# Norm and transposes of the next stage inside the expert loop, scan preparation ordered by function, bias rows in the product, x by batches

**Profiler page.** How to read it: one execution, slowest core, us unless ns; L and a number is a source line. 1 busy time by engine, 2 the same in 40 slices (tenths; PEclk the granted TensorE clock), 3 DMA queues, 4 the chain that set the end, 5 groups by cost and what they waited for, 6 DMA issues and landing times.

```text
span 3374.7 us, 46707 instructions
## 1 busy us (share of the span) xinstructions
PE 2950.0 (87%) x16728; PEld 1315.7 (39%) x16728; DVE 2407.9 (71%) x4819; ACT 1733.6 (51%) x2366; POOL 403.7 (12%) x583
## 2 busy tenths in 40 slices
PE   3799999799993788559999989999649999999995
PEld 1334444366661222223444435666422333333324
DVE  6888888255555999688888844555648888888874
ACT  1266666533224888324666663332134777777772
POOL 2011111100000233211111110000000000000001
PEclk8699999899996899778999999999867999999997
DMA  4310110000000000140111000000060111111001
GB/s 107 93 28 19 28 28 10 1 1 0 0 1 11 0 1 1 28 127 27 28 28 28 19 1 1 0 0 1 17 157 26 29 34 34 32 27 26 19 6 30
DMA packets 65389, 88.52 MB, mean 26 GB/s; under 512 B 11448, under 2 KB 41784, under 8 KB 64440
## 3 DMA queue, kind: packets, MB, share of 16 engines
q1 hardware_dynamic: 65192, 85.93, 10.3%
HBM read 59.94 MB, written 22.54 MB: 24 GB/s over the span
## 4 chain that ended last, share of the span: by engine, by line
PE 46%; DVE 6%; issue 3%; ACT 2%; SPq 2%; DMA 1%; POOL 1%; DVEq 0%; POOLq 0%; ACTq 0%
PE psum L553 11%; PE psum L678 11%; PE psum L658 10%; PE psum L854 6%; PE psum L843 3%; DVE m_max L575 1%; ACT e_t L772 1%; PE psum L549 1%; PE psum L687 1%; SPq L495 1%; DMA k_dram<-k_parts 1%; DVE q_stack L1376 1%; PE psum L269 1%; PE psum L1025 1%; DVE h_tok L237 1%
## 5 line engine op out<-in xcount | busy, mean ns | idle before, releaser
L575 DVE TENSOR_REDUCE m_max<-psum 128x4 f32<-128x512 f32 (+4 forms) x2304 | 1389.7, 654 | 260.8 <-PE psum L553 248.8
L772 ACT ACTIVATE e_t<-psum 128x1024 f32<-128x1024 f32 (+3 forms) x1280 | 1077.1, 893 | 538.2 <-PE psum L658 534.8
L553 PE MATMUL psum<-k_stack,q_stack 96*128 96x512 bf16 (+3 forms) x3328 | 812.6, 320 | 10.7 <-DVE m_max L575 6.4
L658 PE MATMUL psum<-q_stack,k_stack 120*128 120x512 bf16 (+4 forms) x2560 | 661.7, 349 | 5.8 <-ACT e_t L772 3.5
L678 PE MATMUL psum<-e_t,v_all 128*9 128x512 f32 (+3 forms) x5120 | 589.2, 532 | 12.4 <-POOL e_t L795 10.9
L553 PEld LDWEIGHTS psum<-k_stack,q_stack 96*128 96x128 bf16 x3328 | 269.2, 99 | 643.4 <-DVE m_max L575 408.3
L854 PE MATMUL psum<-h_t,k_stack 128*128 128x512 f32 x1024 | 465.3, 598 | 7.9 <-DVE e_t L942 7.9
L983 ACT ACTIVATE e_t<-psum 128x512 f32<-128x512 f32 x256 | 152.0, 597 | 496.6 <-PE psum L854 496.5
L942 DVE TENSOR_TENSOR e_t<-e_t,psum 128x512 f32<-128x512 f32 x256 | 175.1, 686 | 288.4 <-ACT e_t L983 286.8
L658 PEld LDWEIGHTS psum<-q_stack,k_stack 97*128 97x128 bf16 (+1 forms) x2560 | 232.1, 98 | 214.2 <-ACT e_t L772 37.7
L795 POOL TENSOR_SCALAR_AFFINE_SELECT e_t<-e_t 128x512 f32<-128x512 f32 x256 | 162.4, 634 | 925.6 <-ACT e_t L772 925.6
(11 more groups left out here) (176 smaller groups left out, 2103.4 us busy)
## 6 DMA issues: line engine op xcount, KB each, us to landing
q_stack<-q_dram SPq DMA_DIRECT2D x144, 192.0 KB
q_dram<-q_parts SPq DMA_DIRECT2D x120, 128.0 KB, 2.4
k_stack<-k_dram SPq DMA_DIRECT2D x48, 192.0 KB
k_stack<-k_dram SPq DMA_DIRECT2D x96, 48.0 KB
k_stack<-in_w SPq DMA_DIRECT2D x2, 2048.0 KB, 8.5
k_dram<-k_parts SPq DMA_DIRECT2D x24, 128.0 KB
q_stack<-m_t SPq DMA_DIRECT2D x128, 24.0 KB
q_stack<-in_zero_rows SPq DMA_DIRECT2D x3, 768.0 KB
```

Source lines behind the costliest of these rows:

```text
L553: ins = pe.matmul(psum[:, bank, o0:o0 + w], q_stack[0:SROWS, head, q0:q0 + P], k_stack[0:SROWS, k_head, k0:k0 + w], start=not diagonal, st ...
L575: dve.tensor_reduce(dst, src, AX.X, ALU.max).then_inc(score_free, 1)
L658: ins = pe.matmul(psum[:, 3 + 2 * p + j, off:CH], k_stack[0:rows, k_head, kt * P:(kt + 1) * P], q_stack[0:rows, head, q0:(h + 1) * CH], st ...
L772: act.activation(e_t[:, k % 2, 2 * p:2 * p + 2, off:CH], psum[:, 3 + 2 * p:5 + 2 * p, off:CH], ACT.Exp).then_inc(e_ready, 1)
```

**Timings so far.**

- median of 3 runs: 3378.0 us (3376.75 to 3378.2)
- the profiled execution: 3376.43 us, span 3374.7 us, granted TensorE clock 0.924
- busy share of the span: TensorE 87%, VectorE 71%, ScalarE 51%, GpSimd 12%
- VectorE in the scan preparation, one batch: statistics 1.64 + 0.64 + 0.17 (L218, L223, L225), normalising: 2.45 us, 2.14 us
- v with its bias (L1217); split of B and C (L1223 to L1227): 1.28 us; 1.21 + 0.68 + 0.42 + 1.22 us
- clamp (L1233, L1234); dt and dt times x (L1237, L1239): 1.22 + 0.69 us; 0.69 + 1.23 us
- TensorE, eight transposes of a batch (L269): 1.04 to 1.97 us
- VectorE in one unit of the expert loop of 5.22 us: two products (L942), sum (L932): 2 x 0.69 us, 1.13 us

**Task.**

```python
def _layernorm(x, eps=1e-05):
    return (x - mean(x)) / sqrt(var(x) + eps)
x = x + 0.5 * _L0_ffn_ref(_layernorm(x), ...)     # causal attention (16 heads of 8), 8 experts, top 2   "ffn0"
x = x + _L0_attn_ref(_layernorm(x), ...)          # state-space scan, 16 states, see below                "ssm"
x = x + 0.5 * _L0_ffn_ref(_layernorm(x), ...)     # the same ffn again                                     "ffn1"
x = x + 0.5 * _L1_ffn_ref(_layernorm(x), ...)     # FFT, product with a matrix, inverse FFT, plus bias     "spec0"
x = x + _L1_attn_ref(_layernorm(x), ...)          # full attention in blocks                               "ring"
x = x + 0.5 * _L1_ffn_ref(_layernorm(x), ...)     #                                                        "spec1"

def _L0_attn_ref(x, Wdt, bdt, WB, WC, A_log, Dp):
    dt = soft_clamp(softplus(x @ Wdt.T + bdt), 0.001, 0.1, 0.5)
    B_param, C_param = x @ WB.T, x @ WC.T
    A = -exp(soft_clamp(A_log, -5.0, 5.0, 0.5))
    ...                                           # h = dA * h + dt * B * x over the 1024 positions, y = C . h + Dp * x
```

**Patch.**

- Expert part of both ffn stages: for batches 0, 1 and 2 the layer norm that the next stage needs is made during the expert loop of the batch after (statistics after unit 1, normalising after unit 3, transposes after unit 9, copies after unit 10). The transposed result lies in `attn_sb`. Tables and weights of the next stage (`spec_loads`, `ssm_loads`) are loaded there as well. The hardware loops over batches are written out.
- Scan preparation: only batch 3 is normalised there. Each batch has buffers of its own in `soft`, the PSUM banks alternate, and ScalarE does Abs and Exp of all batches, then all Ln, then all Tanh; VectorE does likewise.
- Spectral stage: the bias is halved, split in three bf16 rows, and added by one more product into the same PSUM bank, so that VectorE does one addition for 512 columns in place of two operations; factor 0.5 is in the matrix. spec0 normalises only batch 3. spec1 normalises all four.
- x is loaded batch by batch, batches 1 to 3 after the weights of the first stage, and stored batch by batch as spec1 ends with each.

```diff
...
+        def load_x(sp, b):
+            sp.dma_start(x_sb[:, b * S:(b + 1) * S].rearrange("p (i d) -> p i d", d=D),
+                         t["x"][b * S:(b + 1) * S, :].rearrange("(i p) d -> p i d", p=P)).then_inc(x_in[b], 16)
+
+        def store_x(sp, b):
+            sp.dma_start(out[b * S:(b + 1) * S, :].rearrange("(i p) d -> p i d", p=P),
+                         x_sb[:, b * S:(b + 1) * S].rearrange("p (i d) -> p i d", d=D)).then_inc(stored, 16)
...
-        def norm_apply(dve, b, sm, rms):
-
+        def norm_apply(dve, b, sm, rms, dst=h_tok, n=None):
 
             var_ready, stats_ready, h_ready, ht_full, ht_ready = sm
-            dve.wait_ge(stats_ready, b + 1)
-            dve.wait_ge(ht_full, CPB * b)
+            n = b if n is None else n
+            dve.wait_ge(stats_ready, n + 1)
+            dve.wait_ge(ht_full, CPB * n)
             for i in range(TPB):
                 if rms:
                     dve.tensor_scalar(tile(z_sb, b, i), tile(x_sb, b, i), mv[:, i, 0:1], rstd[:, i:i + 1],
                                       ALU.subtract, ALU.mult)
-                ins = dve.tensor_scalar(h_tok[:, i * P:(i + 1) * P], tile(x_sb, b, i), mv[:, i, 0:1],
+                ins = dve.tensor_scalar(dst[:, i * P:(i + 1) * P], tile(x_sb, b, i), mv[:, i, 0:1],
...
+                def own_stats(b):
+                    if tag == "ffn0":
+                        dve.wait_ge(x_in[b], 16)
+                    norm_stats(dve, b, norm_sm, link)
+
+                own_stats(0)
+                norm_apply(dve, 0, norm_sm, causal)
+                own_stats(1)
...
+                if tag == "ffn0":
+                    for b in range(1, B):
+                        load_x(sp, b)
...
+            NX_STATS, NX_APPLY, NX_TURN = 1, 3, 9
+            h_next = q_words[:, 0:S]
+
+            def sp_(sp):
+                sp.wait_ge(norm_done, CPB * GROUPS * B)
+                for dst, name in next_loads:
+                    sp.dma_start(dst, t[name]).then_inc(next_in, 16)
+                sp.wait_ge(next_in, 16 * len(next_loads))
...
+                        if b and n == NX_TURN:
+                            if more:
+                                pe.wait_ge(x2_ready, CPB * (b + 2))
+                            turn_pe(pe, b - 1, nx_ready, nt_full, nt_ready, h_next, 1)
                         if more and n == AT_H2:
+                            pe.wait_ge(nt_ready, CPB * b)
                             turn_pe(pe, b + 1, h2_ready, h2t_full, h2t_ready, h2, 1)
                     down(NU - 1)
 
                 turn_pe(pe, 0, attn_in, at_full, at_ready, stage, 1)
                 project_pe(pe, 0, at_ready, x2_full, x2_ready, 1)
                 turn_pe(pe, 0, h2_ready, h2t_full, h2t_ready, h2, 1)
-                with pe.Fori(0, B - 1) as b:
-                    experts_of(b, True)
-                experts_of(B - 1, False)
+                for b in range(B):
...
+                        if b and n == NX_STATS:
+                            norm_stats(dve, b - 1, (nx_var, nx_rstd, nx_ready, nt_full, nt_ready), next_link)
+                        if b and n == NX_APPLY:
+                            norm_apply(dve, b - 1, (nx_var, nx_rstd, nx_ready, nt_full, nt_ready), False, h_next)
...
+                        if b and n == NX_TURN + 1:
+                            turn_act(act, b - 1, nt_full, nt_ready, seq(attn_sb, b - 1), 1.0, 1)
...
+                norm_pool(pool, B - 2, (nx_var, nx_rstd, nx_ready, nt_full, nt_ready), None, False)
+
+            return pe_, dve_, act_, pool_, sp_
...
+        cs, sn, nsn, wr, wi, p1, p2 = (q_words[:, S + i * P:S + (i + 1) * P] for i in range(7))
+        ones_rows = work[0:65, 3, 0:P // 2].bitcast(BF16)
+        bias_rows = work[0:65, 3, P // 2:P // 2 + CH // 2].bitcast(BF16)
+        bias_in, half_bias, bias_rest = work[0:1, 4, :], work[0:1, 5, :], work[0:1, 2, :]
+        bias_mid = o_t[0:1, 0, 0:CH // 2].bitcast(BF16)
+        spec_loads = [(cs, "dft_cos"), (sn, "dft_sin"), (nsn, "dft_nsin"), (wr, "w_real"), (wi, "w_imag"),
+                      (bias_in, "spec_bias")]
+
         def spectral(tag):
-            (var_ready, stats_ready, h_ready, ht_full, ht_ready, y_full, y_read, d_link, in_sem, m_full, m_read) = signals(
-                "spec", "var_ready stats_ready h_ready ht_full ht_ready y_full y_read d_link in_sem m_full m_read")
+            (var_ready, stats_ready, h_ready, ht_full, ht_ready, y_full, y_read, d_link, in_sem, m_full, m_read,
+             bias_set, bias_high, bias_split) = signals(
+                "spec", "var_ready stats_ready h_ready ht_full ht_ready y_full y_read d_link in_sem m_full m_read "
+                "bias_set bias_high bias_split")
             sm = (var_ready, stats_ready, h_ready, ht_full, ht_ready)
-            cs, sn, nsn, wr, wi, p1, p2 = (work[:, i // 4, (i % 4) * P:(i % 4 + 1) * P] for i in range(7))
-            bias = work[:, 2, 0:P]
-            loads = [(cs, "dft_cos"), (sn, "dft_sin"), (nsn, "dft_nsin"), (wr, "w_real"), (wi, "w_imag")]
             m_op = wo
+            in_moe = range(B - 1) if tag == "spec0" else ()
+            fresh = [b for b in range(B) if b not in in_moe]
 
             def sp_(sp):
-                for dst, name in loads:
-                    sp.dma_start(dst, t[name]).then_inc(in_sem, 16)
-                sp.dma_start(bias, t["spec_bias"].partition_broadcast(P)).then_inc(in_sem, 16)
+                if tag == "spec1":
+                    for dst, name in spec_loads:
+                        sp.dma_start(dst, t[name]).then_inc(in_sem, 16)
+                    for b in range(B):
+                        sp.wait_ge(y_read, CPB * (b + 1))
+                        store_x(sp, b)
+
+            def loaded(eng):
+                if tag == "spec1":
+                    eng.wait_ge(in_sem, 16 * len(spec_loads))
 
             def pe_(pe):
-                pe.wait_ge(in_sem, 16 * 6)
+                loaded(pe)
                 for i, (a, b_, c_, d_) in enumerate(((wr, cs, wi, sn), (wi, cs, wr, nsn))):
-
                     pe.matmul(psum[:, 4, i * P:(i + 1) * P], a, b_, start=True, stop=False)
                     ins = pe.matmul(psum[:, 4, i * P:(i + 1) * P], c_, d_, start=False, stop=True)
                 ins.then_inc(m_full, 1)
                 pe.wait_ge(m_read, 1)
                 pe.matmul(psum[:, 5, 0:P], p1, cs, start=True, stop=False)
                 pe.matmul(psum[:, 5, 0:P], p2, nsn, start=False, stop=True).then_inc(m_full, 1)
+                turn_pe(pe, 0, h_ready, ht_full, ht_ready, h_tok)
                 pe.wait_ge(m_read, 2)
-                with pe.Fori(0, B) as b:
-                    turn_pe(pe, b, h_ready, ht_full, ht_ready, h_tok)
+                pe.wait_ge(bias_split, 1)
+                for b in range(B):
+                    if tag == "spec1" and b:
+                        turn_pe(pe, b, h_ready, ht_full, ht_ready, h_tok)
                     for c in range(CPB):
-                        pe.wait_ge(ht_ready, CPB * b + c + 1)
-                        pe.wait_ge(y_read, CPB * b)
+                        if b in fresh:
+                            pe.wait_ge(ht_ready, CPB * fresh.index(b) + c + 1)
+                        if b >= 2:
+                            pe.wait_ge(y_read, CPB * (b - 2) + c + 1)
+                        bank = (2, 6)[b % 2] + c
+                        pe.matmul(psum[:, bank, :], ones_rows, bias_rows, start=True, stop=False)
                         for i in range(4):
                             k = 4 * c + i
-                            ins = pe.matmul(psum[:, 2 + c, i * P:(i + 1) * P], h_t[:, k * P:(k + 1) * P], m_op[:, :],
-                                            start=True, stop=True)
+                            src = h_t[:, k * P:(k + 1) * P] if b in fresh else tile(attn_sb, b, k)
+                            ins = pe.matmul(psum[:, bank, i * P:(i + 1) * P], src, m_op[:, :], start=False, stop=i == 3)
                         ins.then_inc(y_full, 1)
 
             def act_(act):
                 act.wait_ge(m_full, 1)
-                act.activation(work[:, 1, P:3 * P], psum[:, 4, 0:2 * P], ACT.Copy).then_inc(m_read, 1)
+                act.activation(q_words[:, S + 5 * P:S + 7 * P], psum[:, 4, 0:2 * P], ACT.Copy).then_inc(m_read, 1)
                 act.wait_ge(m_full, 2)
-                act.activation(m_op[:, :], psum[:, 5, 0:P], ACT.Copy, scale=1.0 / D).then_inc(m_read, 1)
-                with act.Fori(0, B) as b:
-                    turn_act(act, b, ht_full, ht_ready, h_t, 1.0)
+                act.activation(m_op[:, :], psum[:, 5, 0:P], ACT.Copy, scale=0.5 / D).then_inc(m_read, 1)
+                loaded(act)
+                act.activation(half_bias, bias_in, ACT.Copy, scale=0.5).then_inc(bias_set, 1)
+                act.wait_ge(bias_set, 3)
+                act.activation(bias_rows[0:1, :], half_bias, ACT.Copy).then_inc(bias_high, 1)
+                for n in range(len(fresh)):
+                    turn_act(act, n, ht_full, ht_ready, h_t, 1.0)
 
```

(197 more changed lines are left out.)

29 lines of the change are left out of this document (13 added, 16 removed).

**Predicted.** Bounds: an engine chain in scan preparation before, VectorE's own work there after; TensorE in the expert loop. The sum 38 + 15 + 5 + 7.5 - 8 = 57.5 us less gives 3320 us, 8 in 10 between 3298 and 3343.

**Effect.** Run time went down by 2.2%.

| kernel | median | runs |
|---|---|---|
| before | 3377.38 us (3375.82 to 3378.2) | 4 |
| changed | 3302.75 us (3301.83 to 3304.75) | 4 |

The ratio is 0.9781, 95% interval 0.9765 to 0.9796: the change takes 74.6 us off. The two profiled executions differ by 73.1 us (span 3374.7 and 3301.6 us), and this is where they lie. Each stretch is cut at the same event in both traces (GpSimd's first copy of the attention output, the last step of the expert part on VectorE, the first scan product on VectorE, the first statistics of a stage).

The account below looks back on a forecast made before the run.

Parts of the forecast that it names:

- Scan preparation: From the loads to the first scan product, 87 us: VectorE's own work and 10 us more remain, 49 us, 38 less.
- Spec0: Spec0, 40 us: loads, three norms and half of VectorE's additions go, 25 us remain, 15 less.
- The two ends: Kernel start and end: with a quarter of x to load and store, 5 us less at each; spec1 2 to 3 less.
- the rows cost what the additions give back: Spec1: bias rows come late and cost what shorter additions give back; 2 to 3 us less with the phase's end.
- Expert loop: Expert loop: six added transpose groups cost 1.04 us each, and as much again where VectorE's statistics delay products; 8 us taken.
- the strongest way to a slower kernel: Expert loop: written-out loops and VectorE's additions delay TensorE over 0.6 us in each of 128 units, ending at 3390; given little.

**Why the prediction held, and where it was short.**

The kernel went from 3377.38 to 3302.75 us. 3320 us were predicted, with 3298 to 3343 as the range: direction and range held, the gain was 74.6 us where 57.5 were forecast. Every term of the sum erred to the same side, so the total is 17 us short.

**The main cause of the measured outcome is that three of four layer norms, with their transposes and copies, and the loads of two stages left the chain between VectorE, GpSimd, TensorE and ScalarE in the scan preparation and in spec0, for an expert loop in which VectorE was idle half of the time.** With the three norms of the scan preparation put back alone the kernel took 3323.83 us, 21.1 more; with those of spec0 put back alone 3313.60 us, 10.9 more; with the loads of both stages put back alone 3315.96 us, 13.2 more, of which 11.6 lie in the two stages. The rest of what was undone is smaller: with the scan preparation batch by batch again it took 3311.62 us, 8.9 more, of which 5.6 lie in the preparation, and with the bias on VectorE 3303.82 us, 1.1 more, which is not the bias: the two spectral stages were together 1.0 us shorter, and the ring stage between them 0.9 longer.

- Scan preparation, forecast 38 us less: 40.15. The forecast let VectorE's own work remain (34.6 us for four batches, 4.6 for one norm) and 10 us of waits. It became 47.7 us, so the waits and gaps were 8.5; two waits for TensorE, 3.48 and 4.02 us, are most of it. By stretches, norms put back cost 22.7 us here (a part of it belongs to the form in which they were put back), loads 6.8, the order by batch 5.6. These are 35.1 of 40.15 us. Where the other 5 lie stays open; no run undoes the buffers and banks of each batch. One candidate is in the trace of the kernel before: its VectorE opened the stage with the scaling of A, for which it waited 10.09 us on the loads and on ScalarE (the line below), and began its first statistics 12.87 us after the last step of the expert loop. The changed kernel has that scaling at the end of the preparation, and begins them 3.7 us after that step, with the loads put back too.
- Spec0, forecast 15 us less: 20.19. **This is the step that was most short.** It counted the norm of batch 3, bias rows, transposes and copies one after another (7 + 2.5 + 3 us), and 12 us for the products of four batches. The trace shows the first product at 9.0 us and not 12.5, since bias rows and transposes go side by side, and 10.6 us from there to the end of the last addition, 2.2 us a batch once TensorE is granted its full clock. That clock is 0.96 in the 10 us of the products, against 0.67, 0.67 and 0.80 in three stretches of 10 us before the change. With the norms put back it was 0.67 in the same 10 us of the stage and 1.00 in the next 10. So the clock rises sooner with the norms gone; why it does is not shown. Norms put back cost 13.1 us of the stage, loads 4.8, the bias on VectorE 1.7; together 19.6 of 20.19.
- The two ends, forecast 5 at the start and 7.5 at the end: 5.6 and 9.8. The load of one batch of x lets the first statistics begin at 6.16 and not 12.32 us. At the end 3.7 us pass from the last addition to the end of the span and not 10.4, where the forecast counted 5 less. The remaining 3.1 us lie in spec1 before it, and the shorter additions are not their source: with the additions long again and no bias rows this stretch was 2.7 us shorter still (37.6 against 40.3 us; in four other traces with the bias rows it was 39.0 to 40.5). The forecast let the rows cost what the additions give back; they cost 2.7 more. What made spec1 shorter apart from them (the order of VectorE's work, alternating banks or written-out loops) was not run alone.
- Expert loop, forecast 8 us more, measured 5.0 (2.50 in each ffn). Each added norm costs 0.9 us, no more than TensorE's time for eight transposes at full clock (1.04 us): the batch period is 90.1 us without and 91.0 us with it. The forecast took extra time for products held back by VectorE's statistics. That did not happen: VectorE has 2.7 us of idle time in each unit of 5.2 us for them.
- Not foreseen: 2.7 us less in ffn1's attention, whose code is the same. Its preparation is granted a higher clock in the trace after (0.69 in the 10 us from the first transposes, against 0.55). The five experiments show 617.2 to 618.3 us for this stretch, the one trace of before 619.9. That the clock makes the whole difference, and why it rises sooner, was not tested.
- What the forecast named as the strongest way to a slower kernel, that written-out loops and VectorE's additions would hold TensorE up in every unit, did not come: with the loops written out and no norm in them a batch took 0.1 us less than before.

Timeline of the kernel before, the opening of its scan preparation on VectorE:

```profile
1023.36 0.17 DVE L1210 TENSOR_SCALAR small<-small 128x16 f32<-128x16 f32 x1 [10.09 <-ACT small L1183]
```

Windows of the kernel before and of the changed kernel, 10 us from the first transposes of ffn1, show that clock (third column from the right):

```profile
1407.70:1417.70 10.00, 8.67 (x22) 4.08 (x22) 3.22 (x19) 2.55 (x3) 6.85 (x8) 0.55 0.07 14
```

```profile
1364.50:1374.50 10.00, 7.34 (x22) 3.90 (x22) 4.49 (x21) 2.55 (x3) 6.88 (x8) 0.69 0.05 10
```

**What to carry to other kernels.**

Look for stages whose time is a chain between engines (norm, root, transpose, copy, product) and for a stage before them that is bound by one engine alone: what the idle engines do of the chain there is free, and only the bound engine's own part is paid (0.9 us a batch here, against 4 to 8 us saved). Load the next stage's weights there too; 11.6 us of two stages hung on a few small tables. To batch ScalarE's functions so that tables change twice and not eight times is worth little once the other engine has work to cover the loads (5.6 us of 40). An operation moved from VectorE to TensorE paid in spec0 (1.7 us), where VectorE's chain would have been the longer, and not in spec1, where its preparation held up the next norm.

**What the runs showed of the hardware.**

- TensorE's clock turns a short delay into a longer one. With the loads put back in their stages, the first product of spec0 came 2.5 us later, but spec0 was 4.8 us longer: three of eight groups of products then ran at the pace of the lower level, 1.2 GHz (2.13 us a group), and not one, before the rest came at that of 2.4 GHz (1.11 us); granted were 0.60 in their stretch against 0.96. "TensorE: Matmul & The Clock Gate" of the Trainium skill, section "Part 1: The HAM clock gate", says that the array has two levels, half clock after idleness and full clock when kept busy; the granted 0.50 in the first 10 us of spec0, where TensorE waits between short groups, and 0.96 behind it agree.
- A change of ScalarE's table cost 1.31 us here: Exp ends at 1023.18 us, the load takes 1.28 us, and Ln starts at 1024.49. "ScalarE: Activation LUTs" of the Trainium skill, section "What ACT_TABLE_LOAD costs", states about 1283 ns for the load, which the trace shows, and about 1380 ns of drain besides, which it does not: no gap stands between Exp's end and the load. With the scan preparation batch by batch again there are six switches more. As an estimate, these would cost 16 us by the page's 2.66 us a switch and 7.9 us by the 1.31 us of the trace, if none of it were covered. The preparation grew by 5.6 us, with part of each load behind VectorE's work, so it is the gap in the trace and not this growth that settles the price of one switch at 1.31 us here.
- Stages that no part of the change touches vary from one trace to the next: the ring stage took between 883.6 and 885.5 us in seven traces. A difference under 2 us in the whole is not to be laid on an edit unless the edit's own stretch shows it.
